# One VectorE and one ScalarE loop for each tile count in a sorted expert-attention stage

### What is the reference?

```python
x = x + tanh(g_xattn[0]) * L0_xattn(layernorm(x), ctx_768)
x = x + tanh(g_ffn[0]) * L0_ffn(layernorm(x))
x = x + tanh(g_xattn[1]) * L1_xattn(layernorm(x), ctx_768)
x = x + tanh(g_ffn[1]) * L1_ffn(layernorm(x))

def L1_ffn(x):
    probs = softmax(x @ router_w + router_b)
    _, top2 = top_k(probs, 2)
    for e in range(4):
        member = (top2 == e).any(-1)
        w_tok = where(member, probs[..., e], 0.0)
        order = argsort(~member, stable=True)
        xg = take_along_axis(x, order[..., None], axis=1)
        q, k, v = (heads(xg @ w[e] + b[e]) for w, b in ((wq, bq), (wk, bk), (wv, bv)))
        att = einsum('bqhd,bkhd->bhqk', q, k) * 0.5
        att = softmax(where(member_sorted[:, None, None, :], att, -1e9))
        y = einsum('bhqk,bkhd->bqhd', att, v) @ wo[e] + bo[e]
        out = out.at[bidx, order].add(w_tok_sorted[..., None] * y)
    return out
```

### What was edited?

VectorE and ScalarE get one loop for each tile count, over as many groups as have it. On VectorE the last group of a count has a body of its own, in which the next group's larger count is found by tests; elsewhere the next count is this one. The group's number is a register that each group raises by one. The new semaphore `max_begun` is only raised.

```diff
@@ -279,6 +279,7 @@
         gt_built = sem("gt_built")
         m_full = sem("m_full")
         m_free = sem("m_free")
+        max_begun = sem("max_begun")
         nm_split = sem("nm_split")
         nmt_full = sem("nmt_full")
         nms_full = sem("nms_full")
@@ -1354,15 +1355,23 @@
                 expert_prepare(g)
             keep_maxima()
             expert_prepare(2)
-            with act.Fori(0, NG, 1) as g:
-                tc = act.value_load(cnti[0:1, bass.ds(g, 1)], min_val=0, max_val=TB)
-                for v in range(1, TB + 1):
-                    with act.If(tc == v):
-                        attend(v, v)
+            a_g = counter(act, "a_g")
+
+            def group(v):
+                attend(v, v)
                 keep_maxima()
-                with act.If(g < NG - 3):
-                    expert_prepare((g + 3) % NG)
+                this = act.snap(a_g, min_val=0, max_val=NG - 1)
+                with act.If(this < NG - 3):
+                    expert_prepare((this + 3) % NG)
                 keep_tokens()
+                act.reg_add(a_g, a_g, 1)
+
+            for v in range(1, TB + 1):
+                many = act.value_load(cnti[0:1, 2 * NG - 1 - TB + v:2 * NG - TB + v], min_val=0, max_val=NG)
+                with act.If(many > 0):
+                    with act.Fori(0, many, 1):
+                        group(v)
+                act.nop()
 
         @block.vector
         def _(dve):
@@ -1574,6 +1583,7 @@
 
                 if not first:
                     wait_count(dve, nmt_full, v_mall)
+                    dve.sem_inc(max_begun, 1)
                 dve.reg_add(v_mall, v_mall, 1)
                 dve.drain()
                 nc.vector.tensor_scalar(mall.rearrange("p q h -> p (q h)"), mrun, -1.0, None, ALU.mult)
@@ -1856,30 +1866,38 @@
             expert_prepare(2)
             split_expert(2)
             one_hot(3)
-            tc = counter(dve, "v_tc")
-            tnext = counter(dve, "v_tnext")
-            dve.reg_mov(tc, tn)
-            t1 = tiles(1)
-            dve.reg_mov(tnext, t1)
-            with dve.Fori(0, NG, 1) as g:
-                slot = dve.snap(g % 4)
-                weight = dve.snap(slot * 8 + TB)
-                for w in range(1, TB + 1):
-                    with dve.If(dve.snap(tnext) == w):
-                        maxima(w, w * P, max_shape(w)[0])
+            v_g = counter(dve, "v_g")
+
+            def group(v, last):
+
+
+                this = dve.snap(v_g, min_val=0, max_val=NG - 1)
+                if not last:
+                    maxima(v, v * P, max_shape(v)[0])
+                else:
+                    tnext = tiles(this + 1)
+                    for w in range(v + 1, TB + 1):
+                        with dve.If(tnext == w):
+                            maxima(w, w * P, max_shape(w)[0])
                 max_end()
-                for v in range(1, TB + 1):
-                    with dve.If(dve.snap(tc) == v):
-                        normalise_out(v, weight)
-                t2 = tiles(g + 2)
-                dve.reg_mov(tc, tnext)
-                dve.reg_mov(tnext, t2)
-                batch = dve.snap(group_at(g) // E)
-                with dve.If(g < NG - 3):
-                    expert_prepare((g + 3) % NG)
-                with dve.If(g < NG - 4):
-                    one_hot((g + 4) % NG)
+                normalise_out(v, dve.snap((this % 4) * 8 + TB))
+                batch = dve.snap(group_at(this) // E)
+                with dve.If(this < NG - 3):
+                    expert_prepare((this + 3) % NG)
+                with dve.If(this < NG - 4):
+                    one_hot((this + 4) % NG)
                 add_out(batch, gates[:, 3:4])
+                dve.reg_add(v_g, v_g, 1)
+
+            for v in range(1, TB + 1):
+                many = dve.value_load(cnti[0:1, 2 * NG - 1 - TB + v:2 * NG - TB + v], min_val=0, max_val=NG)
+                with dve.If(many > 1):
+                    with dve.Fori(0, many - 1, 1):
+                        group(v, False)
+                dve.nop()
+                with dve.If(many > 0):
+                    group(v, True)
+                dve.nop()
 
 
 # ---- launch ----
```

### What does the profiler show before the change?

One profiled execution on the slowest core, in us unless ns is written; L12 is line 12 of the kernel. 1 busy time (PEld: TensorE's weight loads), 2 busy tenths in 40 slices (PEclk: granted clock), 3 DMA queues, 4 the chain that ended last, 5 costly groups with the idle time before them and its releaser, 6 DMA issues.

```text
span 1258.8 us, 18651 instructions
## 1 busy us (share of the span) xinstructions
PE 829.6 (66%) x4566; PEld 394.5 (31%) x4567; DVE 619.7 (49%) x1133; ACT 458.9 (36%) x626; POOL 186.4 (15%) x223
## 2 busy tenths in 40 slices
PE   4675306258888744467647787677777877869775
PEld 2453105023333234345324443233323232222312
DVE  6227883154334074633425564646584754737501
ACT  1213831115444621222213343234342633626373
POOL 7000001000100010123213233030304003020100
PEclk9656757559789855556768998779898988979898
DMA  2000000343300001111313223323312204000001
GB/s 72 1 0 1 0 0 7 33 40 30 35 2 24 3 1 25 37 26 27 44 23 38 29 34 43 35 30 31 38 20 30 29 7 47 4 3 0 2 1 36
DMA packets 49578, 27.95 MB, mean 22 GB/s; under 512 B 16758, under 2 KB 49311, under 8 KB 49439
## 3 DMA queue, kind: packets, MB, share of 16 engines
q1 hardware_dynamic: 47989, 26.04, 16.4%
q10 hardware_dynamic: 1449, 0.40, 0.1%
HBM read 5.30 MB, written 1.05 MB: 5 GB/s over the span
## 4 chain that ended last, share of the span: by engine, by line
PE 44%; issue 17%; ACT 13%; DVE 13%; DMA 4%; DVEq 4%; SPq 3%; POOLq 1%; POOL 0%; ACTq 0%
PE bank L851 11%; ACT arena L1289 9%; PE bank L837 8%; PE bank L788 6%; DMA KS<-arena 4%; PE bank L1047 3%; DVE arena L1568 2%; PE bank L937 2%; PE bank L756 2%; PE bank L949 2%; SPq L399 2%; PE bank L885 2%; SPq L400 2%; DVE arena L1378 1%; PE bank L722 1%
## 5 line engine op out<-in xcount | busy, mean ns | idle before, releaser
L1568 DVE TENSOR_REDUCE arena<-bank 128x2 f32<-128x1024 f32 (+4 forms) x290 | 309.1, 1084 | 176.7 <-PE bank L788 130.0
L1289 ACT ACTIVATE arena<-bank 128x1024 f32<-128x1024 f32 (+1 forms) x290 | 280.9, 990 | 250.5 <-PE bank L837 235.3
L788 PE MATMUL bank<-KS,QS 125*128 (+2 forms) x848 | 183.1, 324 | 68.2 <-ACT arena L1289 34.0
L837 PE MATMUL bank<-QS,KS 128*128 (+1 forms) x720 | 185.6, 359 | 52.7 <-DVE arena L1568 34.0
L851 PE MATMUL bank<-arena 128*9 128x512 f32 (+3 forms) x1440 | 161.4, 528 | 29.9 <-ACT arena L1289 24.4
L788 PEld LDWEIGHTS bank<-KS,QS 125*128 (+1 forms) x848 | 83.9, 105 | 166.0 <-issue 126.5
L837 PEld LDWEIGHTS bank<-QS,KS 128*128 (+1 forms) x720 | 60.4, 101 | 202.3 <-issue 173.8
L885 PE MATMUL bank<-ident,arena 128*128 128x128 f32 x212 | 36.9, 321 | 50.7 <-issue 27.7
L570 POOL COPY arena<-arena 128x576 f32 (+1 forms) x20 | 13.8, 690 | 374.7 <-PE bank L851 365.5
L538 POOL TENSOR_TENSOR arena<-arena 128x256 f32<-128x256 f32 (+1 forms) x27 | 24.6, 913 | 284.3 <-ACT arena L1255 284.3
L1047 PE MATMUL bank<-arena 128*128 128x128 bf16 (+3 forms) x192 | 44.5, 392 | 32.5 <-issue 32.5
(11 more groups left out here) (250 smaller groups left out, 975.5 us busy)
## 6 DMA issues: line engine op xcount, KB each, us to landing
QS<-arena SPq DMA_DIRECT2D x48, 128.0 KB
KS<-arena SPq DMA_DIRECT2D x24, 128.0 KB
QS<-arena SPq DMA_DIRECT2D x30, 64.0 KB
KS<-arena SPq DMA_DIRECT2D x30, 64.0 KB
QS<-arena SPq DMA_DIRECT2D x12, 96.0 KB
KS<-arena SPq DMA_DIRECT2D x12, 96.0 KB
Wraw<-in_L_ffn_wq_dram SPq DMA_DIRECT2D x17, 64.0 KB, 1.8
Wraw<-in_L_ffn_wk_dram SPq DMA_DIRECT2D x17, 64.0 KB, 1.9
```

The costliest lines, as they stand in the source:

```text
L788: t = nc.tensor.matmul(ring[max_slot(j)][:, b, jj * (512 // mh):jj * (512 // mh) + n], QS[0:MAXR, bass.ds(at + (h * HS + qt * P), P)], KS[ ...
L837: t = nc.tensor.matmul(ring[score_slot(x)][:, b, jj * N:(jj + 1) * N], KS[:, bass.ds(at + (h * HS + kt * P), P)], QS[:, bass.ds(at + h * H ...
L1289: nc.scalar.activation(to, ring[score_slot(x)][:, :, 0:hp * N], ACT.Exp).then_inc(s_free, 1)
L1568: nc.vector.tensor_reduce(mrun[:, at:at + 2 * mh].rearrange("p (b j) -> p b j", b=2), ring[max_slot(j)][:, :, :].rearrange("p b (j k) -> p ...
```

### What were the times without the change?

| what | value |
|---|---|
| time, median of 3 runs | 1259.02 us (1257.5 to 1264.71) |
| the profiled execution's own time | 1260.55 us |
| its span in the profile | 1258.8 us |
| mean granted TensorE clock | 0.783 |
| busy: TensorE matmul / VectorE / ScalarE / GpSimd | 66% / 49% / 36% / 15% |
| chain that ended last: TensorE / issue / ScalarE / VectorE / DMA | 44% / 17% / 13% / 13% / 4% |

### Faster or slower?

Change in run time: -5.0%.

The kernel after takes 1197.48 us (median of four, 1191.45 to 1202.94), the one before 1260.12 us on the same chip: a ratio of 0.9498, 95% interval 0.9439 to 0.9557, or 62.6 us less. The forecast was 1244 us with a range of 1228 to 1258: the right side, but a quarter of the size.

What follows compares the result with a forecast made beforehand. The prediction took TensorE to lead the expert stage, stopped by late VectorE reductions. Of 34.0 us of waits, 12 stay, then 5 for the branch back and 2 for new code, saving 15 from 1259: 1244 us, range 1228 to 1258.

Steps and rivals of the forecast that it cites:

- TensorE leads: Expert stage: TensorE feeds ScalarE and VectorE, so a late VectorE stops it at group starts; 34.0 us in ten waits.
- ScalarE's tests give nothing: Expert stage: removing ScalarE's tests gains nothing of its own, as its first exponential came right behind its scores.
- the gap of 7.05 us: Largest tile count: VectorE's issue time between its add and next reduction, read as branch back plus failed tests.
- The step of the sum that failed first: Group starts: ten TensorE waits for row reductions, 34.0 us, each keep about 1.2 us, leaving at most 22 us.
- the ring: Expert stage: three PSUM pairs that let TensorE run only a few steps ahead of the other engines.
- The second: VectorE's loops: about 5 us left for the branch back and 2 us for entering new code at each count.
- The third: Group starts: the gain was drawn from TensorE's 34.0 us of waits for row reductions, 22 us at most.
- The rival, slower by code met for the first time: VectorE and ScalarE add issue waits like TensorE's 27.7 us, giving 1272 us; slower by over 0.5% had chance 0.11.

### Why was the prediction right in direction and wrong in size?

The main cause: the code of VectorE's one loop was loaded again in every group, about five packets of 8 KB (128 instructions) each time, and VectorE stood while it waited for them. With that loop and all its tests left as they were, only moved by 60 instructions, the packets between the first and the last add fell from 76 to one and the kernel took 1203.29 us where the old one took 1260.18 us: 57 us against the 62.6 of the change. Length alone does not do it: with the new loops made up to 281 instructions long by code that never runs, near the 284 of the old one, the kernel took 1193.93 us, and with that code cut in two and the longest of these loops moved by a block of 40 more instructions 1217.05 us, with the waits back in that loop alone. These runs agree if code is loaded in pieces with edges at fixed places: the old loop lay over four pieces of 128 instructions, and over three once it was moved. The change gained because its loops are short enough to lie over one or two, not because they hold fewer tests.

- *Right: TensorE leads, and a VectorE that is late at the start of a group stops it.* TensorE's waits for the reductions fell from 34.0 to 0.2 us, and the end moved with them.
- *Right: ScalarE's tests give nothing.* With ScalarE's new loops alone the kernel took 1259.23 us, with VectorE's alone 1196.63 us.
- *Wrong: the gap of 7.05 us was read as the branch back plus failed tests, growing with their number.* At the group start with this gap, one failed test of the old kernel waited 4.00 us, the two others 0.14 us each, and the branch back 2.72 us; in the moved loop they wait 0.13 to 0.14 us and 0.23 us. Eight failing tests added to every group of the new kernel cost about 11 us in all (1208.54 us). The gaps of 4.60 us at a two-tile start, with one failed test ahead of the reduction, and of 4.58 us at a three-tile start, with two, already spoke against a price by the test.
- *The step of the sum that failed first: each of the ten waits of TensorE for the reductions, 34.0 us together, keeps one reduction of 1.2 us, so at most 22 us are to be had.* TensorE keeps 0.2 us of these waits in all. When VectorE reduces the first pair at once, the ring is free before TensorE comes round to it. The 12 us that were held back were all given.
- *The second: 5 us kept for the branch back and 2 us for new code.* The wait behind the branch back is 0.23 us in the moved loop, and none is to be seen at the four-tile start of the new kernel, where the reduction begins 0.18 us behind the add. New code at each tile count shows as no more than 0.5 us of issue wait on VectorE, ahead of the step behind the maxima.
- *The third, and the largest: only the 34.0 us of TensorE's waits for reductions were counted.* The gain of 62.6 us is 28.6 us more than all of them; the sum put two things at nothing. VectorE's issue waits ahead of its first reductions and of the first step behind the maxima were 63.2 us, and 21.5 of them stood ahead of that step; TensorE waited 10.6 us for what it makes, in three waits, and in the new kernel it does not. And a stall costs more than its length: behind the gap TensorE ran 6 us at a granted clock of 0.53, eight matmuls taking 1.90 us in place of 1.05, so a four-tile group gained 10.0 us from a gap of 7 us. From the first to the last add the profile has TensorE's matmuls busy for 521.1 us in the kernel before, at a mean granted clock of 0.86, and for 495.6 us at 0.91 in the kernel with VectorE's new loops alone, with 3,072 records in both: some 25 us for the same work (498.8 us at 0.90 in the kernel after, with 23 records fewer). In return TensorE's waits for ScalarE ahead of the add grew from 15.0 us before to 22.1 us after.
- *The rival, slower by code met for the first time, did not come.* TensorE's issue waits at the change of count stayed (27.7 and 29.2 us), and VectorE added no more than the 0.5 us.

The tests' own share is small: the moved loop with all its tests is 5.8 us above the new kernel, and the intervals of the two ratios to the kernel before (0.9479 to 0.9590 and 0.9439 to 0.9557) overlap, so it isn't told from nothing.

What stays open is the size of what VectorE's sequencer holds. The edges of the pieces are inferred from where the old kernel stalls, not read. The two moves, one that took a loop off an edge and one that put a loop over one more, came out as they say. Counted in 8 KB pieces, loops over up to three stayed loaded and loops over four did not; counted in pieces of 16 KB with every second of these edges, the loops that stayed lie over one or two and those that did not over three. The runs don't part the two. The Trainium skill, Runtime: NRT & Kernel Launch, "Instruction fetch mechanics", says that a taken branch to code outside a window of two 16 KiB blocks waits for it to be fetched. The trace agrees with the wait, 2.72 and 4.00 us, and with two blocks only if they are counted in the second way; the queue moved packets of 8 KB.

### What carries over to other kernels?

An engine that waits for "issue" right behind a loop's branch or a skipped body may be waiting for its code: look whether the instruction queue has packets in every pass of a loop that should have been loaded once. Before rewriting such a loop, move it by a block that never runs; where 60 instructions of padding give most of the gain, the place and the length of the loop are the cause, and any later edit ahead of it can bring the wait back. When pricing a stall that stops TensorE, add the slower matmuls behind it.

### What did the runs show of the hardware that was not expected?

- A loop of 284 instructions costs 57 us more or less in 16 passes by where it starts in the program (1260.18 and 1203.29 us).
- Code came in packets of 8 KB on the instruction queue, and a branch that had to wait for code stood 2 to 4 us: the chain shows 2.72 and 4.00 us in one group start, 2.91 and 1.98 us in the next.
- A loop of 281 instructions, 131 of them skipped by one test, loaded nothing anew (31 packets against 27, 1193.93 us); with that code cut in two, and moved by a block of 40 instructions, it waited 6.79, 4.43 and 5.17 us (1217.05 us).
- The granted clock stood at 0.53 for the 6 us behind a standstill of 7 us and was 1.00 in the 46 us after it.
